# A graph network of five layers on one core: turned rows kept in DRAM for two attention stages, and a three-operand sum moved to TensorE

## The chip, the cores and the metric

The kernel runs on one core of a Trainium2 chip. The metric is the device time of one execution, in microseconds (us). The core has five engines that each run their own list of instructions in order: TensorE (PE in the profile), VectorE (DVE), ScalarE (ACT), GpSimd (POOL) and SyncE (SP, which here issues DMAs). They wait for each other by semaphores. Data lies in DRAM, is worked on in SBUF (128 partitions), and TensorE writes its results to the eight banks of PSUM.

## The reference

50,000 edges of a graph join rows of a table with 64 features. Four layers follow each other, each with a residual and a layer norm:

```
edge_index = jnp.stack([src, dst])
x = _layernorm(x + _L0_gnn_ref(x, edge_index, edge_weight, ...))    # TAG convolution, twice, five hops each
x = _layernorm(x + _L1_gnn_ref(x, edge_index, ...))                 # mean of neighbours, then attention (v2)
x = _layernorm(x + _L2_gnn_ref(x, edge_index, edge_weight1, ...))   # mean of neighbours with a root weight
x = _layernorm(x + _L3_gnn_ref(x, edge_index, ...))                 # attention (v1), dense
```

Three pieces matter for the change. The second convolution of the first layer ends in `leaky_relu(out + b, 0.01)`, where `out` is a sum over hops, and then the layer norm of the whole layer:

```
out = x @ W[0]
for k in range(1, K + 1):
    h = segment_sum(h[row] * norm[:, None], col)
    out = out + h @ W[k]
return out + b
```

Both attentions sum the features of an edge's source, weighted by softmax shares for four heads (`agg = segment_sum(x[src] * coef)`), put the four sums through a matrix, and add the row itself before the layer norm (the residual).

## The kernel before

**Tiling.** Only rows at which edges end are worked on. The 50,000 edges, sorted by their end, are 391 tiles of 128, in NG = 49 groups of eight tiles. A group is a 128x512 array: 128 partitions by eight tiles of 64 features. Sums over the edges of one end are running sums along the tiles, on VectorE. "Turned" is a group with features on the partitions, which four transposes on TensorE (L455 in `turn_tensor`) and a copy on ScalarE from PSUM to SBUF (L465 in `turn_scalar`) make; TensorE needs it so to multiply by weights.

**Stages.** They run one after the other: the hops of the first layer downward, the hops upward (k = 4 to 0), mean "h", the logits and softmax of v2, attend v2, mean "x3", the logits and softmax of v1, attend v1. The change touches five of them.

*Last upward hop (k = 0).* GpSimd gathers the rows of `u` by eight indirect DMAs a group (L812), into a ring of six group buffers. VectorE weights them (L847) and forms the running sums (L861, L874) in a ring of three. Then `x1_rows` does seven operations on a group, all on VectorE: sums + y (y is loaded from DRAM by SP), + the row of biases, the leaky ReLU as a max, + the input rows xc, the row sums, their scaling by -1/64, and the subtraction of the mean (L1515 to L1530). ScalarE squares (L1768); `x1_spread` sums the squares on VectorE (L1501); ScalarE takes the inverse root (L1770, L1772); `x1_scale` multiplies (L1506). VectorE's order is: spread of the group before, weighting and sums of this one, scale of the group before, `x1_rows` of this one. TensorE has nothing there but one small product at the end.

*Mean stages.* In three lanes, TensorE turns the group's own rows (into `xT`) and its mean (into `aT`), multiplies both, and SP stores the results. In mean "x3" the result, normalized, is written to `aT` again (L594), turned: it is x3, which attend v1 needs. In mean "h", `xT` is x1 turned, which attend v2 needs.

*Attend stages.* VectorE weights the source features for four heads (L2728), forms running sums of 128x256 for each tile (L2742) and weights the group's own rows (L2749). In three lanes, a chain of numbered steps per group does the rest: turn the raw rows to `xT` (T0: L455 and L465, steps 0 and 1), turn the heads in two halves q (`heads_tensor`, L2563 and L2564, into the lane's bank and one shared: PS[4], in v2 also PS[7]), copy them (ScalarE, L2582), multiply by the stacked head weights (L2571), in v1 add the centred residual (L2573), normalize (L531, L542, L540, L590), turn back and copy (L2619). In v2 SP stores the result; in v1 GpSimd scatters it to the output by eight indirect DMAs (L2700). SP loads the source features and the raw rows, two groups ahead, and stores the running sums.

**Order.** The order on each engine is written out by a small planner: every step of a lane's chain has a number, the lanes stand a third of the chain's length apart, and `Staggered` merges them by number. In the attend stages the chain has 25 steps in v2 and 15 in v1 (HD = 8 is the number of the step after the heads). VectorE takes the chain's steps at due times between its own operations.

## Time and profile before

| | us |
|---|---|
| median of three runs | 11137.98 (11134.2 to 11155.11) |
| the profiled execution | 11120.76 |
| its span | 11119.0 |
| last upward hop | 6577 to 7211 |
| mean "h" | 7214 to 7840 |
| attend v2 | 8590 to 9174 |
| mean "x3" | 9174 to 9830 |
| attend v1 | 10426 to 11119 |

Over the whole span GpSimd is busy for 6410.7 us (58%), TensorE for 5959.4 (54%), VectorE for 5348.6 (48%), ScalarE for 3227.7 (29%). These are averages over stages with different limits, so the stages are read one by one. Columns of the views are named with the first group of each below; "x" is a count, "idle before" the time for which the engine did nothing just ahead of such an instruction, and what follows an arrow is the work that ended that idle time.

### The profile page before, as it was taken

What the parts mean: (1) busy time and instruction counts of PE and PEld (TensorE: products, weight loads), DVE (VectorE), ACT (ScalarE), POOL (GpSimd) and SP (SyncE); (2) the same over time, 40 slices, a digit from 0 to 9 for tenths busy, and PEclk for the clock granted to TensorE, in tenths of its full rate; (3) what the DMA queues carried; (4) which work ended last, traced back from release to release, by engine and by line L of the source; (5) the groups of instructions that cost most, each with busy time, mean ns of one, the idle gap of its engine ahead of it and who ended that gap; (6) DMA issues with size and microseconds to landing.
All of it is one profiled execution on the core that took longest, in us unless ns stands there. A gap on an engine that the chain in (4) does not pass through costs nothing. (4 is left out here: it accounts for less than half of the span.)

```text
span 11119.0 us, 77459 instructions
## 1 busy us (share of the span) xinstructions
PE 5959.4 (54%) x19953; PEld 3127.0 (28%) x19953; DVE 5348.6 (48%) x14589; ACT 3227.7 (29%) x5537; POOL 6410.7 (58%) x6274
## 2 busy tenths in 40 slices
PE   1364546555556874555454510079686994620377
PEld 1352323222223432222121200034222652310254
DVE  2123444444444555645554657734335983430565
ACT  0002324333332323333232310024233772210233
POOL 6415666665765546666666667566563006657456
PEclk7556777777777987777676755589798996765798
DMA  5243322222225762222222222222232552222343
GB/s 156 62 50 100 99 82 86 87 82 91 72 87 156 219 187 71 91 71 88 74 82 71 92 72 68 71 56 67 62 65 59 187 163 55 65 53 51 92 132 102
DMA packets 1086302, 1021.92 MB, mean 92 GB/s; under 512 B 653551, under 2 KB 709245, under 8 KB 1073313
## 3 DMA queue, kind: packets, MB, share of 16 engines
q1 hardware_dynamic: 847422, 884.62, 25.6%
q0 software_dynamic: 200480, 130.29, 5.9%
q10 hardware_dynamic: 37955, 2.05, 0.4%
q8 instruction: 160, 2.62, 0.1%
q14 instruction: 285, 2.33, 0.1%
HBM read 494.44 MB, written 599.31 MB: 98 GB/s over the span
## 5 line engine op out<-in xcount | busy, mean ns | idle before, releaser
L812 POOL DMA_INDIRECT gathered<-u,place_of_source x1564 | 1615.4, 1033 | 851.2 <-issue 468.6
L812 POOL DMA_INDIRECT gathered<-hop,place_of_source x1564 | 1591.1, 1017 | 838.1 <-issue 474.8
L812 POOL DMA_INDIRECT gathered<-x,row_of_source x782 | 807.6, 1033 | 470.7 <-issue 257.5
L861 DVE SCALAR_TENSOR_TENSOR sums<-sums,same_as_before,weighted 128x64 f32<-128x64 f32 x3510 | 987.6, 281 | 161.3 <-remote 41.7
L531 PE MATMUL bank<-dense_tmp,mean 128*128 128x512 f32 x980 | 604.7, 734 | 464.2 <-remote 178.0
L874 DVE SCALAR_TENSOR_TENSOR first_node_sum<-sums,ends_first,first_node_sum 128x64 f32<-128x64 f32 x2786 | 778.0, 279 | 75.4 <-remote 30.1
L812 POOL DMA_INDIRECT gathered<-in_x_dram,dst_index x392 | 392.7, 1002 | 473.0 <-DMA xc<-gathered 348.2
L2700 POOL DMA_INDIRECT out_dram<-lane_out,node_to_write x392 | 392.4, 1001 | 358.4 <-ACT lane_out L2619 246.7
L812 POOL DMA_INDIRECT pair<-h_sage,row_of_source x391 | 399.1, 1021 | 305.3 <-issue 237.3
L812 POOL DMA_INDIRECT gathered<-y,place_of_source x391 | 404.2, 1034 | 269.6 <-issue 115.5
L812 POOL DMA_INDIRECT gathered<-x_with_place,src_index x391 | 398.0, 1018 | 228.7 <-issue 141.7
L812 POOL DMA_INDIRECT source_row<-x,row_of_source x391 | 401.9, 1028 | 190.9 <-issue 125.4
L847 DVE TENSOR_TENSOR weighted<-gathered,bank 128x512 f32<-128x512 f32 (+1 forms) x490 | 332.6, 679 | 224.0 <-DMA gathered<-hop,place_of_source 88.0
L835 PE MATMUL bank<-sums,goes_on_into 128*128 128x64 f32 x22 | 7.3, 435 | 800.0 <-DVE sums L861 800.0
L531 PEld LDWEIGHTS bank<-dense_tmp,mean 128*128 128x128 f32 x980 | 203.7, 229 | 824.5 <-issue 261.6
L531 PE MATMUL bank<-dense_a,center 128*128 128x512 f32 x588 | 394.2, 780 | 67.7 <-DVE dense_a L555 40.7
L2563 PE MATMUL bank<-ident,heads 128*128 128x128 f32 x1568 | 375.9, 284 | 79.5 <-ACT lane_gt L2582 32.3
L700 PE MATMUL bank<-dense_xT,w 128*128 128x512 f32 x196 | 173.0, 980 | 419.4 <-remote 259.3
L531 PE MATMUL bank<-dense_yT,bd_l 128*128 128x512 f32 x196 | 152.6, 871 | 453.1 <-DVE dense_out L516 330.8
L542 ACT ACTIVATE dense_tmp<-bank,eps_col 128x512 f32<-128x512 f32 x490 | 332.8, 679 | 203.7 <-remote 110.9
L2742 DVE SCALAR_TENSOR_TENSOR head_sums<-head_sums,same_as_before 128x256 f32<-128x256 f32 x780 | 379.6, 487 | 24.5
L1255 PE MATMUL bank<-conv_out,cat 128*128 128x16 f32 x992 | 210.4, 352 | 319.5 <-issue 319.5
(533 smaller groups left out, 14609.1 us busy)
## 6 DMA issues: line engine op xcount, KB each, us to landing
head_sums<-head_sums SPq DMA_DIRECT2D x98, 1024.0 KB
y<-conv_out SPq DMA_DIRECT2D x294, 256.0 KB
conv_out<-y SPq DMA_DIRECT2D x245, 256.0 KB
hop<-sums SPq DMA_DIRECT2D x196, 256.0 KB
turned<-rows_turned SPq DMA_DIRECT2D x196, 256.0 KB
cat<-turned SPq DMA_DIRECT2D x196, 256.0 KB
u<-conv_out SPq DMA_DIRECT2D x196, 256.0 KB
lane_raw<-x SPq DMA_DIRECT2D x196, 256.0 KB
```

The lines of the kernel that those rows point to most:

```text
L531: m = e.matmul(W.bank[l][b][:, :], w, W.b(v, l), start=i == 0, stop=i == len(pairs) - 1)
L542: m = e.activation(W.b(o, l), src_ap, func, bias=v[:, 0:1], scale=scale)
L700: e.matmul(W.bank[0][1][:, :], wts["w00"][:, 0, :], W.b("xT", 0), start=True, stop=True)
L812: return e.indirect_dma_start(out=into, out_offset=None, in_=tab, in_offset=bass.IndirectOffsetOnAxis(ap=index, axis=0), bounds_check=top, ...
L835: e.matmul(carried_b, link[:], s[:, K8 - 2, :], start=True, stop=True).then_inc(st.carried.handle, 1)
L847: e.tensor_tensor(weighted[g % 2][:, 0:n, :], st.rows_of(g), over(st.weight[:, cols], D), ALU.mult).then_inc(st.weighed.handle, 1)
L861: e.scalar_tensor_tensor(s[:, k, :], b, go[:, t:t + 1], m[:, k, :], ALU.mult, ALU.add).then_inc(st.summed.handle, 1)
L874: e.scalar_tensor_tensor(h, row_, flast[:, t:t + 1], h, ALU.mult, ALU.add).then_inc(st.headed.handle, 1)
L1255: i = e.matmul(PS[5 + m // 2 % 2][:, at_:at_ + 2 * K8], one_hot[m % 2][:, s_, :], values[m % 2][:, s_, :, :].rearrange("p v k -> p (v k)") ...
L2563: e.matmul(to, o[:, at_], ident[:], start=True, stop=False, is_transpose=True)
L2700: e.indirect_dma_start(out=out, out_offset=bass.IndirectOffsetOnAxis(ap=scat[:, t:t + 1], axis=0), in_=W.out[0][0][:, k * D:(k + 1) * D], ...
L2742: e.scalar_tensor_tensor(s[:, k, :], b, go[:, t:t + 1], s[:, k, :], ALU.mult, ALU.add).then_inc(summed.handle, 1)
```

## The change

Three parts.

**The last hop.** `x1_rows` has four operations in place of seven. TensorE adds the row of biases, y and the sums by three products with the identity matrix into one of two PSUM banks (`x1_add`), and ScalarE writes 0.01 times the result to SBUF (`x1_small`). VectorE takes the larger of the two, adds xc, takes the row sums, and subtracts the mean in one operation that scales too. `x1_rows` now works on the group before, spread and scale on the one before that.

```diff
+                e.wait_ge(*x1_scaled(g + 1))
                 e.wait_ge(*xc_in_got[g % 3](16 * (g // 3 + 1)))
-                e.tensor_tensor(v, sums[g % 3][:], y_in[g % 3], ALU.add).then_inc(x1v.handle, 1)
+                e.tensor_tensor(v, z, v, ALU.max).then_inc(x1v.handle, 1)
...
+            def x1_add(e, g):
+
+                z = PS[6 + g % 2][:, :]
+                if g >= 2:
+                    e.wait_ge(*x1v(4 * (g - 2) + 1))
+                e.wait_ge(*y_got[-1][g % 3](16 * (g // 3 + 1)))
+                e.matmul(z, ident[:], wts["b1_row"][:].rearrange("p (a d) -> p a d", a=1).to_broadcast([P, K8, D]), start=True, stop=False)
+                e.matmul(z, ident[:], y_in[g % 3].rearrange("p k d -> p (k d)"), start=False, stop=False)
+                e.wait_ge(*ups[-1].ended(g))
+                e.matmul(z, ident[:], sums[g % 3][:].rearrange("p k d -> p (k d)"), start=False, stop=True).then_inc(x1_added.handle, 1)
...
+                    def x1_small(g):
+                        e.wait_ge(*x1_added(g + 1))
+                        if g >= 2:
+                            e.wait_ge(*ups[-1].added(g - 1))
+                        e.activation(v_buf[g % 2], PS[6 + g % 2][:, :].rearrange("p (k d) -> p k d", d=D), ACT.Copy, scale=0.01
+                                     ).then_inc(x1_scaled.handle, 1)
+                    x1_small(0)
                     for g in range(NG):
-                        e.wait_ge(*x1v(7 * g + 7))
+                        if g + 1 < NG:
+                            x1_small(g + 1)
+                        e.wait_ge(*x1v(4 * g + 4))
                         e.activation(q_buf[g % 2], v_buf[g % 2], ACT.Square).then_inc(squared.handle, 1)
...
-                                e.wait_ge(*x1v(7 * (g - 3) + 4))
+                                e.wait_ge(*x1v(4 * (g - 3) + 2))
```

The last line is SP's, for the load of y. On VectorE one group of the last hop stood so before, from the scale of one group to the weighting of the next (`conv_out` is the work buffer, `root` the inverse root, `cat` the squares):

```order
L1506 TENSOR_TENSOR conv_out_1<-conv_out_1,root_1 128x512
L1515 TENSOR_TENSOR conv_out_1<-sums_1,conv_out_1 128x512
L1517 TENSOR_TENSOR conv_out_1<-conv_out_1,b_row 128x512
L1520 SCALAR_TENSOR_TENSOR conv_out_1<-conv_out_1 128x512
L1522 TENSOR_TENSOR conv_out_1<-conv_out_1 128x512
L1526 TENSOR_REDUCE mean_1<-conv_out_1 128x8
L1528 TENSOR_SCALAR mean_1<-mean_1 128x8
L1530 TENSOR_TENSOR conv_out_1<-conv_out_1,mean_1 128x512
L1501 TENSOR_REDUCE mean_1<-cat_1 128x8
L847 TENSOR_TENSOR weighted_1<-gathered_1,bank 128x512
```

And so now, on the same engine and at the same place (lines of the changed kernel; `bank` in the second row is TensorE's sum):

```order
L1520 TENSOR_TENSOR conv_out_1<-conv_out_1,root_1 128x512
L1527 TENSOR_TENSOR conv_out_1<-bank,conv_out_1 128x512
L1529 TENSOR_TENSOR conv_out_1<-conv_out_1 128x512
L1533 TENSOR_REDUCE mean_1<-conv_out_1 128x8
L1535 SCALAR_TENSOR_TENSOR conv_out_1<-mean_1,conv_out_1 128x512
L1515 TENSOR_REDUCE mean_1<-cat_1 128x8
L849 TENSOR_TENSOR weighted_1<-gathered_1,bank 128x512
```

Two operations of 128x512 and one of 128x8 are gone; the rest stand in the order of before.

**The mean stages.** Each stores its turned rows to a table `turned` in DRAM, 49 stores of 256 KB per stage, and ScalarE's copy into that buffer waits for the store of the lane's round before.

```diff
+            if kind == "h":
+                g = MEAN_LANES * r + W.place
+                yield W.n(r, 2)
+                e.wait_ge(*W.at(r, 0, 2))
+                e.dma_start(turned[g * P:(g + 1) * P, :], W.b("xT", 0)).then_inc(W.x_kept.handle, 16)
+            else:
+                g = MEAN_LANES * r + W.place
+                yield W.n(r, ROWS_OUT[kind])
+                e.wait_ge(*W.at(r, 0, ROWS_OUT[kind]))
+                e.dma_start(turned[(NG + g) * P:(NG + g + 1) * P, :], W.b("aT", 0)).then_inc(W.a_kept.handle, 16)
...
-            yield from turn_scalar(e, W, j, 0, "xT")
-            yield from turn_scalar(e, W, j, 2, "aT")
+            yield from turn_scalar(e, W, j, 0, "xT", W.x_kept)
+            yield from turn_scalar(e, W, j, 2, "aT", W.a_kept)
```

**The attend stages.** The turn T0 is gone, and the chain is two steps shorter (23 in v2, 13 in v1). v2 loads the turned x1 where it loaded the raw one. v1 needs both, the raw rows for VectorE and the turned ones for TensorE, so it has one more load of 256 KB a group. The raw rows are now loaded one group ahead instead of two.

```diff
-        HD = 8
+        HT, HD = 0, 6
...
-                    yield from turn_tensor(e, W, j, 0, piece(W, "raw1"), True)
-                    yield W.n(j, 2)
+                    yield W.n(j, HT)
+                    e.wait_ge(*(W.loaded[0] if v2 else mine_in[l])(16 * (j + 1)))
...
-                    yield from turn_scalar(e, W, j, 0, "xT")
...
+                        if v2:
+                            if g >= LANES:
+                                e.wait_ge(*at(g - LANES, HD + 8))
+                            e.dma_start(lanes[l].b("xT", 0), turned[g * P:(g + 1) * P, :]).then_inc(lanes[l].loaded[0].handle, 16)
+                            return
                         if g >= LANES:
                             e.wait_ge(*owned(g - LANES + 1))
-                            e.wait_ge(*at(g - LANES, 1))
-                        e.dma_start(raw[l], columns(x1 if v2 else tab, g, CB)[:, :, 0:D]).then_inc(lanes[l].loaded[0].handle, 16)
+                        e.dma_start(raw[l], columns(tab, g, CB)[:, :, 0:D]).then_inc(lanes[l].loaded[0].handle, 16)
+                        if g >= LANES:
+                            e.wait_ge(*at(g - LANES, HD))
+                        e.dma_start(lanes[l].b("xT", 0), turned[(NG + g) * P:(NG + g + 1) * P, :]).then_inc(mine_in[l].handle, 16)
...
-                        if g + 2 < NG:
-                            load_raw(g + 2)
+                        if 2 <= g and g + 1 < NG:
+                            load_raw(g + 1)
```

Since the planner sorts by step numbers, the order on TensorE moves in v1. From the last transpose of a group's second half to the first of the next heads it was, in one of two groups out of three:

```order
L2564 MATMUL bank<-ident,head_sums_2 128x128
L455 MATMUL bank<-ident,lane_raw_4 128x128 x4
L2571 MATMUL bank<-lane_gt_2,g_stack 128x512 x2
L2573 MATMUL bank<-lane_xT_4,center 128x512
L2563 MATMUL bank<-ident,heads_2 128x128
```

And now, in every group, 32 transposes (16 of a group's second half, 16 of the next one's first) stand together, then (TensorE, attend v1, the end of one such run to the start of the next):

```order
L2600 MATMUL bank<-ident,head_sums_2 128x128
L2607 MATMUL bank<-lane_gt_2,g_stack 128x512 x2
L2609 MATMUL bank<-lane_xT_4,center 128x512
L2607 MATMUL bank<-lane_gt_2,g_stack 128x512 x2
L455 MATMUL bank<-ident,lane_aT_4 128x128 x4
L533 MATMUL bank<-lane_tmp_3,mean 128x512
L2599 MATMUL bank<-ident,heads_2 128x128
```

The products of two groups, between which heads stood before, have moved together, and the turn of the raw rows is gone.

## Rows read from the trace of the kernel before

**Rows 1.** Busy times by stage: start:end length, then as named in the first line.

```profile
core 0: us, PE busy (x) PEld busy (x) DVE busy (x) ACT busy (x) POOL busy (x), PEclk, DMA share, GB/s
6577.00:7214.00 637.00, 0.69 (x2) 0.50 (x2) 466.34 (x1273) 55.80 (x147) 410.24 (x391) 0.50 0.22 68
7214.00:7840.00 626.00, 540.33 (x1812) 228.11 (x1813) 239.50 (x1065) 216.00 (x356) 405.02 (x391) 0.91 0.22 63
8590.00:9174.00 584.00, 542.46 (x2648) 338.63 (x2648) 533.16 (x687) 408.00 (x686) 1.12 (x2) 0.97 0.55 177
...
10426.00:11119.00 693.00, 520.83 (x2550) 338.71 (x2550) 444.36 (x588) 258.65 (x441) 393.45 (x393) 0.90 0.40 125
```

**Rows 2.** Groups by line, last upward hop: busy, mean ns, idle before and releasers.

```profile
line engine op names shapes xcount | busy us, mean ns | idle before us <-releasers
L812 POOL DMA_INDIRECT gathered<-u,place_of_source x389 | 408.2, 1049 | 159.8 <-issue 117.7 <-DVE weighted L847 42.1
...
L1768 ACT ACTIVATE cat<-conv_out 128x512 f32<-128x512 f32 x49 | 30.8, 629 | 615.2 <-DVE conv_out L1530 526.2 <-DVE mean L1528 61.8 <-DVE mean L1526 27.2
```

**Rows 3.** VectorE in order of time, one group of the last hop.

```profile
start us, us, engine line op out<-in xcount [idle before <-releaser]
6901.75 0.68 DVE L1506 TENSOR_TENSOR conv_out<-conv_out,root 128x512 f32<-128x512 f32 x1
...
6903.07 0.69 DVE L1517 TENSOR_TENSOR conv_out<-conv_out,b_row 128x512 f32<-128x512 f32 x1
6903.79 0.69 DVE L1520 SCALAR_TENSOR_TENSOR conv_out<-conv_out 128x512 f32<-128x512 f32 x1
...
6905.97 0.17 DVE L1528 TENSOR_SCALAR mean<-mean 128x8 f32<-128x8 f32 x1
...
6907.56 0.69 DVE L1501 TENSOR_REDUCE mean<-cat 128x8 f32<-128x512 f32 x1 [0.70 <-ACT cat L1768]
...
6912.09 0.68 DVE L1506 TENSOR_TENSOR conv_out<-conv_out,root 128x512 f32<-128x512 f32 x1
```

**Rows 4.** First and last gather of that hop, and VectorE's last instruction.

```profile
6577.54 0.99 POOL L812 DMA_INDIRECT gathered<-u,place_of_source  x1 [25.37 <-DMA u<-conv_out]
...
7146.91 0.99 POOL L812 DMA_INDIRECT gathered<-u,place_of_source  x1 [0.30 <-issue]
...
7210.09 0.69 DVE L1506 TENSOR_TENSOR conv_out<-conv_out,root 128x512 f32<-128x512 f32 x1 [0.61 <-ACT root L1772]
```

**Rows 5.** VectorE in order of time, attend v2.

```profile
8907.55 2.28 DVE L2749 TENSOR_TENSOR heads<-own_rows,logits 128x2048 f32<-128x2048 f32 x1
...
8918.80 2.29 DVE L2749 TENSOR_TENSOR heads<-own_rows,logits 128x2048 f32<-128x2048 f32 x1
```

**Rows 6.** TensorE in order of time, attend v1.

```profile
10800.62 0.60 PE L455 MATMUL bank<-ident,lane_raw 128*128 128x128 f32 x4
10801.06 1.88 PE L2571 MATMUL bank<-lane_gt,g_stack 128*128 128x512 f32 x4
10802.78 1.02 PE L2573 MATMUL bank<-lane_xT,center 128*128 128x512 f32 x2
10803.63 0.27 PE L2563 MATMUL bank<-ident,heads 128*128 128x128 f32 x1
```

**Rows 7.** Mean "x3" in order of time: one lane's aT written, and overwritten.

```profile
9454.29 0.68 DVE L594 TENSOR_TENSOR lane_aT<-bank,lane_tmp 128x512 f32<-128x512 f32 x1
...
9460.86 0.59 ACT L465 COPY lane_aT<-bank 128x512 f32<-128x512 f32 x1 [0.28 <-PE bank L455]
```

**Rows 8.** DMA issues: names, queue, kind, count, KB each, us to landing.

```profile
own_rows<-h_sage SPq DMA_DIRECT2D x49, 256.0 KB, 4.0
```

**Rows 9.** Groups by line, attend v1.

```profile
L2563 PE MATMUL bank<-ident,heads 128*128 128x128 f32 x784 | 195.1, 291 | 74.8 <-ACT lane_gt L2582 32.3 <-remote 21.9 <-PE bank L2564 11.3
```

**Rows 10.** VectorE in order of time, attend v1, two early groups and the last.

```profile
10434.54 2.28 DVE L2749 TENSOR_TENSOR heads<-lane_raw,bank 128x2048 f32<-128x2048 f32 x1
...
10443.10 2.28 DVE L2749 TENSOR_TENSOR heads<-lane_raw,bank 128x2048 f32<-128x2048 f32 x1
...
11048.78 2.28 DVE L2749 TENSOR_TENSOR heads<-lane_raw,bank 128x2048 f32<-128x2048 f32 x1
```

**Rows 11.** Waits, attend v1: us in total, times, longest.

```profile
engine line waited for: us in total, times, longest us
...
ACT lane_gt L2582 <- remote: 128.5, 42, 6.5
...
PE bank L2563 <- ACT lane_gt L2582: 32.3, 4, 10.9
```

More of the change, by code:

```diff
@@ L464, in turn_scalar @@
             e.wait_ge(*W.at(r, l, n + 1))
+            if kept is not None:
+                e.wait_ge(*kept(16 * r))
             e.copy(W.b(into, l), W.bank[l][0][:, :]).then_inc(W.chain[l].handle, 1)
@@ L1022, in means_sync @@
             stores_end(e, W)
+            e.wait_ge(*(W.x_kept if kind == "h" else W.a_kept)(16 * W.rounds))
     def means_tensor(e, st, lanes, kind):
@@ L1730, in _ @@
                     steps = late_steps(dense_tensor, e)
-                    for n, st in enumerate(ups):
+                    for n, st in enumerate(ups[:-1]):
                         for g in range(NG):
-                            if st.k:
-                                steps.to(late(n * NG + g - 0.2))
+                            steps.to(late(n * NG + g - 0.2))
                         carry_tensor(e, st, sums[(NG - 1) % 3])
                     steps.end()
+                    for W in dense:
+                        e.wait_ge(*W.at(W.rounds - 1, 0, DENSE_STEPS))
+                    for g in range(NG - 1):
+                        x1_add(e, g)
+                    carry_tensor(e, ups[-1], sums[(NG - 1) % 3])
+                    x1_add(e, NG - 1)
                 @block.scalar
@@ L2502, in attend @@
         got = [sem(f"features_loaded{i}", 16 * n) for i, n in enumerate(in_slots(LANES, lambda g: 1))]
-        mine_in = [sem(f"own_loaded{i}", 16 * n) for i, n in enumerate(in_slots(LANES, lambda g: 1))] if v2 else None
+        mine_in = [sem(f"own_loaded{i}", 16 * n) for i, n in enumerate(in_slots(LANES, lambda g: 1))]
         shared_ = sem("shares_in_bank", 0 if v2 else NG)
@@ L2546, in turned_in @@
             def turned_in(g):
-                return at(g, 6)
+                return at(g, HT + 4)
             def heads_tensor(e, W, g):
@@ L2767, in _ @@
                     last = (NG - 1) // LANES * STEPS + (NG - 1) % LANES * APART
-                    steps.to(due(NG - 1, 0.8) if v2 else last + 2)
+                    steps.to(due(NG - 1, 0.8) if v2 else last + HT)
                     e.wait_ge(*summed(T - 1))
-                    e.wait_ge(*at(NG - 1 - len(more), 7))
+                    e.wait_ge(*at(NG - 1 - len(more), HT + 5))
                     e.matmul(PS[4][:, 0:W4], link[:], S[(NG - 1) % NS][:, K8 - 2, :], start=True, stop=True).then_inc(carried.handle, 1)
```

56 lines of the change are left out of this document (27 added, 29 removed).

## The prediction, made before the changed kernel was run

> **What bounds the kernel now.** The program is a row of stages, one after the other on one core, so each edit is priced in the stage where it stands. I read the busy times stage by stage first [rows 1], then the rows by line [rows 2, 9], the order of time on single engines [rows 3 to 7, 10], the transfers [rows 8] and the waits [rows 11]. The profiled execution took 11120.76 us at a span of 11119.0; the median of the three runs, 11137.98, lies 17.2 above it. I sum against the execution and add 17.2 at the end. About 0.2%, 22 us, is what a measurement of this kernel can tell from no change.
>
> Five stages are touched. In the last upward hop (637 us) no engine is full: VectorE is busy for 466 us, GpSimd for 410 [rows 1]. Two paces explain it. GpSimd's own is 8 gathers a group at 1.049 us each and 117.7 / 383 = 0.307 us between them [rows 2], so 8 x 1.356 = 10.85 us; the 391 gathers need 530 us. VectorE's is 6912.09 - 6901.75 = 10.34 us, back to back but for one wait of 0.70 us for ScalarE's Square [rows 3]. VectorE is hardly faster than GpSimd: a lag that it picks up is worked off at half a microsecond a group. It does pick one up: GpSimd waited for its weighting 42.1 us in 6 places [rows 2], and after the last gather, at 7146.91, VectorE works on until 7210.78 [rows 4]. This tail of 64 us is six groups, as many as there are buffers, so the lag was at its limit when the gathers ended. The stage takes 25 us for a store (before the first gather, unchanged), 530 of gathers, 42 of waits and 64 of tail.
>
> In mean "h" TensorE is busy for 540 of 626 us [rows 1]. In attend v2 VectorE is full: 533 of 584 us [rows 1], one group every 8918.80 - 8907.55 = 11.25 us [rows 5]. In attend v1 nothing is: TensorE 521, VectorE 444, GpSimd 393 of 693 us [rows 1]. Its first groups come at VectorE's pace, 8.56 us apart, but the 48 steps from the first L2749 to the last take 11048.78 - 10434.54 = 614.2 us, 12.8 each [rows 10]. It is bound by hand-overs between TensorE, ScalarE and VectorE.
>
> **The last hop.** VectorE loses two operations of 128x512 (6903.79 - 6903.07 = 0.72 us each) and the scaling of the means (0.17, with its gap 0.20) [rows 3]; the sum, max, row sum and subtraction that stay are taken at today's prices, although one now reads PSUM. 10.34 - 1.64 = 8.70 us. The three sums go to TensorE. A 128x512 product of two passes takes 10803.63 - 10802.78 = 0.85 us in attend v1 at a clock that is mostly 2.4 GHz [rows 6]; TensorE is all but idle in the last hop, with a granted clock of 0.50 [rows 1], 1.2 GHz, so I take 1.7 us. Only the third product follows VectorE's sums: 1.7 and ScalarE's copy, 0.63 by its Square [rows 2], with some 0.3 of hand-overs, 2.6 us. It is hidden, as VectorE does scaling, max, addition, row sum and subtraction of the groups before in that time (0.60 + 0.72 + 0.73 + 0.72 + 0.69 = 3.5 us by the steps of rows 3) and wants the copy only a group later. ScalarE has the copy ahead of Square, so that without this cover of 0.9 us each further microsecond would delay Square, and VectorE with it. The y load on SP waits for the addition of three groups before, which is no later than today's.
>
> So VectorE, at 8.70, gets 2.15 us a group ahead of GpSimd's 10.85. A lag as of today is gone after 30 groups, and GpSimd's gathers end the stage: 6577.54 [rows 4] + 530 = 7108, then a last group. That is its spread, weighting and sums (6912.09 - 6907.56 = 4.5 us), the 2.6 above, rows (2.9) and the spread, root and scaling of two groups in turn (some 2 x 4): 18 us, with the landing of the last gather and what lag is left 23. End 7131 instead of 7211: **-80**. Bounds: -36, if the 42 us of waits return and only the tail shrinks, as 80 - 42 = 38 less 2; and -105, if gathers go at the median of 0.997 us, as 391 x 0.052 = 20 more, and nothing of the lag is left. I stay at -80, since the 2.15 us of reserve per group stand against a stall that built up within some groups; the mean of 1.049 already holds the gathers that VectorE's traffic draws out.
>
> **The stores.** Each mean stage gets 49 stores of 256 KB, and ScalarE's turning copy waits for the one of the round before. In mean "h" the buffer is reused a round of three groups later, some 38 us (3 x 626 / 49). In mean "x3" it is nearer: aT is written by 9454.29 + 0.68 = 9454.97 and overwritten by ScalarE's copy for the lane's next group at 9460.86, 5.9 us later [rows 7], the nearest of the distances. A load of the same size lands in 4.0 us [rows 8]; the row for a store is lacking. Nothing waits unless a store takes 1.9 us longer than that load; at twice its time ScalarE comes 8.0 - 5.9 = 2.1 us late in the nearest places, and if a third of the 49 groups paid that, it were +34. The store's issue stands ahead of the table's store on SP, which has nothing else to do there but loads a round ahead. The 16 DMA engines are busy to 0.22 in mean "h" [rows 1]. In sum **0**.
>
> **Attend v2.** Gone are four transposes and a copy per group. TensorE gets them off in 10801.06 - 10800.62 = 0.44 us [rows 6]: 49 x 0.44 = 22 us if TensorE sets the pace. It does not: VectorE's cadence has no hole [rows 5]. I take **0**, with -22 and +10 (a first load that comes late, as 2 x 4.0 us and a hand-over) for the range. By TensorE's 542 busy of 584 us [rows 1] alone one would take the 22. The Trainium skill, Perfetto Trace Analysis, section Identifying the Most-Contended Engine, advises against it: TensorE's headroom is judged by its weight loads' busy share, not by its matmuls'. That share is 338.63 / 584 = 58% here, and by it too the saving is 0.
>
> SP loads the turned x1 of group g behind a wait for a late step of group g-3. Behind it in SP's queue is the store of the next group's sums, four buffers deep, so that a wait of a few microseconds costs nothing.
>
> **Attend v1.** The turn goes, 0.44 us on TensorE and 0.59 on ScalarE a group, and a second load comes (49 x 256 KB, DMA share now 0.40 [rows 1]); both are issued when the sums of the group before are done, which leaves over 8 us (a VectorE group) for 4.0 of landing. TensorE is on the path most of the time: -49 x 0.44 = -22. The heads of a group are also no longer behind a turn that waits for a load or ScalarE; TensorE stood idle ahead of L2563 for 74.8 us in all [rows 9]. But the planned order changes with 13 steps in place of 15. Today the head transposes of one group come right behind those of the group before in every third group only; elsewhere a product or turn lies between. In the new order it is every group. As all groups share bank PS[4], the next one's transposes wait there for ScalarE's copy of the last. That makes 33 new places (two thirds of 49). The ideal price is 0.18 + 0.59 + 0.18 = 0.95 us (two hand-overs and a copy): 33 x 0.95 = +31. Against this half of the 74.8 go, say -39, since half of today's places with a gap lose it. Sum -22 + 31 - 39 = **-30**. It is the weakest term. Bounds: no group can go faster than GpSimd's 8 scatters at 1.00 us (393.45 / 393 [rows 1]) and 0.31 between, as with the gathers: 10.5, so (12.8 - 10.5) x 48 = -110; and upward the last rival below.
>
> Sum: -80 + 0 + 0 - 30 = -110; 11120.8 - 110 + 17.2 = 11028, **11030 us**.
>
> **The rivals.**
> *Attend v1 at its pace.* The waits of VectorE on the normalization and of ScalarE on TensorE, 128.5 us in 42 places without a shown releaser [rows 11], hang on today's uneven order, and the even one frees them. Then v1 gives up to -110, and 11138 - 80 - 110 = 10948. For it: 8.56 us does occur between groups [rows 10]. Against: nothing shows what releases these 42.
>
> *Attend v1 unchanged.* The new places eat what the turn gave: 11138 - 80 = 11058; with the low bound of the hop 11138 - 36 = 11102.
>
> *The last hop does not do what it says.* If the third product and copy take more than 3.5 us on the slow clock, Square comes late by the rest, and from 1.64 late VectorE is at 10.34 again. Lag and tail stay. 11138 - 30 = 11108, or 11138 - 22 = 11116 with only the turn won.
>
> *Slower.* A place where one group's transposes follow on another's costs not 0.95 but what the wait of TensorE for ScalarE's copy before L2563 costs today, 32.3 / 4 = 8.1 us [rows 11]. 33 x 8.1 = 267; less the 61 for turn and gaps and 80 of the hop it is +126: 11264. It decides from (61 + 80 + 22) / 33 = 4.9 us per place. For it speaks the 10.9 us of the longest; against it that such waits are four only, though every third group has the place.
>
> *Attend v2 wins its 22 us:* 11006, within the forecast's own range.
>
> **How the numbers follow.** Forecast (10990 to 11050) 0.42; v1 at its pace (10935 to 10990) 0.2; v1 unchanged (11050 to 11110) 0.23; hop without gain (about 11110 to 11150) 0.08; slower (over 11160) 0.07. Faster by over 0.2% (below 11116): 0.86, within 0.2%: 0.07, slower: 0.07. The range, 10935 to 11105, leaves out the last two cases.
>
> **What the profile after would show.** The last hop some 80 us shorter, its last gather near 7108 and VectorE done within 25 us of it; VectorE's group there with holes, and GpSimd's waits for L849 (L847 today) near none. Mean stages at 626 and 656 us, attend v2 at 584, within 10. Attend v1 near 660 us, with one regular distance of about 12 between groups instead of a pattern of three. I am wrong if VectorE's group in the last hop stays over 10 us, if ScalarE's turning copies wait for a store, or if TensorE's idle time ahead of the heads (L2599 then) grows beyond 75 us.

## The result, and the profile after

The changed kernel takes 11291.38 us (median of ten runs, 11259.67 to 11323.9) against 11124.07 for the kernel before in the same comparison (11092.03 to 11177.9): ratio 1.0149, 95% interval 1.0128 to 1.0169. It is slower, and lies outside the predicted range of 10935 to 11105. The profiled execution of it took 11326.5 us at a span of 11324.8.

Where the 205.8 us between the two profiled spans lie, I read from the first and the last instruction of each stage. Ahead of the last hop the trace is 29.3 us later (first gather at 6606.84, at 6577.54 before [rows 4]), where nothing was changed. The last hop, from its first gather to the first of mean "h", is 2.9 shorter; mean "h", from its first gather to the first of the next stage, is 34.7 longer (668.3 in place of 633.6). In attend v2 the 48 distances between VectorE's own-rows weightings, from the first to the last, take 686.6 us in place of 531.1: **+155.5**. Those of attend v1 take 627.7 in place of 614.2: +13.5. The rest is -24.4. So one stage holds three quarters of the difference, and it is one that the prediction priced at nothing.

Busy times by stage of the changed kernel (start:end length, then as named in the first line; the stages are last hop, mean "h", attend v2, mean "x3", attend v1; before: [rows 1]):

```profile
core 0: us, PE busy (x) PEld busy (x) DVE busy (x) ACT busy (x) POOL busy (x), PEclk, DMA share, GB/s
6604.00:7240.00 636.00, 254.38 (x296) 84.44 (x296) 396.74 (x1127) 84.96 (x196) 398.10 (x391) 0.62 0.22 69
7240.00:7905.00 665.00, 554.74 (x1822) 232.29 (x1822) 241.25 (x1070) 217.85 (x357) 405.30 (x391) 0.90 0.26 79
8640.00:9380.00 740.00, 587.64 (x2452) 358.43 (x2452) 541.87 (x689) 386.70 (x638) 1.00 (x1) 0.88 0.45 140
9380.00:10033.00 653.00, 360.17 (x1178) 202.09 (x1178) 297.69 (x1126) 174.38 (x294) 403.91 (x391) 0.74 0.27 80
10625.00:11325.00 700.00, 506.79 (x2354) 340.77 (x2354) 447.74 (x591) 235.83 (x393) 391.50 (x393) 0.86 0.47 142
```

In the last hop VectorE has lost 466.34 - 396.74 = 69.6 us of work, and the stage is as long as it was. In attend v2 VectorE works 542 us, as before, in a stage 156 us longer: it has become an engine that waits. TensorE waits there too, and its granted clock falls from 0.97 to 0.88.

**Attend v2.** VectorE in order of time, two groups of the changed kernel (start, us, engine, line, operation; in brackets the idle time before it and what ended it; before: [rows 5]):

```profile
9013.70 2.29 DVE L2792 TENSOR_TENSOR heads<-own_rows,logits 128x2048 f32<-128x2048 f32 x1
9017.93 0.75 DVE L594 SCALAR_TENSOR_TENSOR lane_a<-lane_a,v_gamma,lane_tmp 128x512 f32<-128x512 f32 x1 [1.95 <-ACT lane_tmp L542]
9019.17 0.75 DVE L592 SCALAR_TENSOR_TENSOR lane_aT<-bank,v_cbeta,lane_tmp 128x512 f32<-128x512 f32 x1 [0.49 <-ACT lane_tmp L542]
9022.40 0.75 DVE L551 SCALAR_TENSOR_TENSOR lane_a<-lane_a,v_nbeta,lane_xT 128x512 f32<-128x512 f32 x1 [2.47 <-ACT lane_b L544]
9023.07 2.29 DVE L2771 TENSOR_TENSOR head_sums<-features,logits 128x2048 f32<-128x2048 f32 x1
9025.27 0.68 DVE L551 SCALAR_TENSOR_TENSOR lane_a<-lane_b,lane_a 128x512 f32<-128x512 f32 x1
9025.87 4.12 DVE L2785 SCALAR_TENSOR_TENSOR head_sums<-head_sums,same_as_before 128x256 f32<-128x256 f32 x8
9029.91 2.28 DVE L2792 TENSOR_TENSOR heads<-own_rows,logits 128x2048 f32<-128x2048 f32 x1
...
9044.81 2.28 DVE L2792 TENSOR_TENSOR heads<-own_rows,logits 128x2048 f32<-128x2048 f32 x1
```

The groups stand 16.2 and 14.9 us apart, where they stood 11.25 apart without a hole. The largest hole, 2.47 us, is a wait for ScalarE's exponent (L544, into `lane_b`). ScalarE in the same microseconds:

```profile
9018.51 0.63 ACT L542 ACTIVATE lane_tmp<-lane_tmp 128x512 f32<-128x512 f32 x1
9020.28 0.59 ACT L2618 COPY lane_gt<-bank 128x512 f32<-128x512 f32 x1 [1.14 <-PE bank L2600]
9021.16 0.59 ACT L2618 COPY lane_gt<-bank 128x512 f32<-128x512 f32 x1 [0.29 <-PE bank L2600]
9021.64 0.72 ACT L544 ACTIVATE lane_b<-lane_a,v_beta 128x512 f32<-128x512 f32 x1
```

The exponent's input comes from VectorE's L594, which ends at 9018.68. ScalarE could start it at 9019.1, when its own L542 is done. But two copies of another lane's heads now stand ahead of it in ScalarE's order, and the first waits 1.14 us for TensorE's transposes (L2600). So the exponent starts 2.5 us late. Before, the same three stood the other way round (ScalarE of the kernel before; the exponent is its L542, the copies L2582):

```profile
8910.53 0.72 ACT L542 ACTIVATE lane_b<-lane_a,v_beta 128x512 f32<-128x512 f32 x1 [0.53 <-DVE lane_a L592]
8911.16 0.57 ACT L2582 COPY lane_gt<-bank 128x512 f32<-128x512 f32 x1
8912.01 0.58 ACT L2582 COPY lane_gt<-bank 128x512 f32<-128x512 f32 x1 [0.29 <-PE bank L2564]
```

The planner's numbers say why. In v2 the exponent was step 14 of its chain, and the second pair of copies of the next lane step 6, a third of 25 later: 6 + 8.33 = 14.33, just behind 14. Both moved down by two, but the lanes' distance shrank with the chain, to 23 / 3 = 7.67. Now the copies are at 4 + 7.67 = 11.67, just ahead of the exponent's 12.

The waits of attend v2 in the changed kernel (engine, line, what it waited for: us in total, times, longest):

```profile
PE bank L533 <- DVE lane_a L551: 124.7, 49, 3.8
DVE lane_a L551 <- ACT lane_b L544: 108.0, 47, 2.5
DVE lane_a L594 <- ACT lane_tmp L542: 45.0, 31, 5.2
```

The wait for the exponent comes in 47 of 49 groups. In the rows it closes a ring: the exponent waits for TensorE's head transposes, VectorE's L551 for the exponent, and TensorE's next product (L533), which stands ahead of further heads, for L551.

**The last hop.** VectorE in order of time, first in a slow stretch, then after the gathers have ended (before: [rows 3]):

```profile
6691.73 0.28 DVE L876 SCALAR_TENSOR_TENSOR first_node_sum<-sums,ends_first,first_node_sum 128x64 f32<-128x64 f32 x1 [1.17 <-remote]
6693.06 0.28 DVE L863 SCALAR_TENSOR_TENSOR sums<-sums,same_as_before,weighted 128x64 f32<-128x64 f32 x1 [1.05 <-remote]
6694.53 0.28 DVE L876 SCALAR_TENSOR_TENSOR first_node_sum<-sums,ends_first,first_node_sum 128x64 f32<-128x64 f32 x1 [1.18 <-remote]
...
6700.93 0.69 DVE L1527 TENSOR_TENSOR conv_out<-bank,conv_out 128x512 f32<-128x512 f32 x1
6707.07 0.69 DVE L1529 TENSOR_TENSOR conv_out<-conv_out 128x512 f32<-128x512 f32 x1 [5.45 <-remote]
...
7206.52 0.28 DVE L863 SCALAR_TENSOR_TENSOR sums<-sums,same_as_before,weighted 128x64 f32<-128x64 f32 x1
7206.72 0.28 DVE L876 SCALAR_TENSOR_TENSOR first_node_sum<-sums,ends_first,first_node_sum 128x64 f32<-128x64 f32 x1
7206.91 0.69 DVE L1520 TENSOR_TENSOR conv_out<-conv_out,root 128x512 f32<-128x512 f32 x1
...
7215.58 0.68 DVE L1520 TENSOR_TENSOR conv_out<-conv_out,root 128x512 f32<-128x512 f32 x1
...
7236.51 0.69 DVE L1520 TENSOR_TENSOR conv_out<-conv_out,root 128x512 f32<-128x512 f32 x1 [0.61 <-ACT root L1802]
```

At the end a group takes 7215.58 - 7206.91 = 8.67 us; the prediction had 8.70. In the slow stretch the same instruction of 0.28 us comes 1.33 to 1.47 us after the one before, in place of 0.20. It waits for VectorE's own previous result, over a microsecond, and the profile names no releaser ("remote" means another core or an unknown queue; there is no other core here). In before and after alike such stretches come: from weighting to weighting the fifth to seventh group take 21.9, 35.7 and 33.2 us before, and 18.6, 32.2 and 32.2 now. GpSimd meanwhile goes on at its pace:

```profile
6691.27 1.00 POOL L814 DMA_INDIRECT gathered<-u,place_of_source  x1 [0.30 <-issue]
6692.57 1.00 POOL L814 DMA_INDIRECT gathered<-u,place_of_source  x1 [0.30 <-issue]
...
7176.87 1.00 POOL L814 DMA_INDIRECT gathered<-u,place_of_source  x1 [0.30 <-issue]
```

Its last gather is at 7176.87, 570.0 us after its first (569.4 before), and VectorE is done 60 us later (64 before). GpSimd waited for the weighting, that is for a free buffer, longer than before (58.4 us against 42.1 [rows 2]), where the prediction had near none:

```profile
L814 POOL DMA_INDIRECT gathered<-u,place_of_source x391 | 398.1, 1018 | 210.3 <-issue 114.5 <-DVE weighted L849 58.4 <-DMA u<-conv_out 37.4
```

The lag can be counted from the starts of gathers and weightings. From the eighth weighting to the last before the gathers end, GpSimd stands 5.6 to 6.0 groups ahead of VectorE before the change, and 5.4 to 6.0 after it, of six buffers. In the changed kernel VectorE gains some half a group on GpSimd in two or three clean groups of 8.7 to 9.0 us; slower groups of up to 18.5 us follow, and clean ones come back when the ring is full and GpSimd has waited. So what the shorter group gains is given back each time.

**Attend v1.** Groups by line, and waits, of TensorE and ScalarE (before: [rows 9, 11]):

```profile
L2599 PE MATMUL bank<-ident,heads 128*128 128x128 f32 x784 | 212.0, 307 | 172.2 <-ACT lane_gt L2618 73.0 <-remote 68.4 <-DVE heads L2792 29.2
```

```profile
ACT lane_gt L2618 <- remote: 175.8, 67, 6.0
PE bank L2599 <- ACT lane_gt L2618: 73.0, 33, 7.4
```

The new back-to-back places show: 33 waits of TensorE for the copy, where there were 4. (The prediction counted 33 new places out of 49; that the number of waits is the same is chance.) TensorE's idle time ahead of the heads grew from 74.8 to 172.2 us.

### The profile page after: what moved, and what is told of

It is laid out like the page before. It is cut to its first block and busy times, and to the rows that moved or that the text cites. A ratio compares the mean times of both kernels' runs of the same rounds, so it can differ in the third digit from the quotient of the medians.

```text
span 11324.8 us, 77178 instructions
## 1 busy us (share of the span) xinstructions
PE 6265.9 (55%) x19855; PEld 3231.4 (29%) x19855; DVE 5284.6 (47%) x14442; ACT 3212.2 (28%) x5488; POOL 6418.0 (57%) x6274
## 5 line engine op out<-in xcount | busy, mean ns | idle before, releaser
L533 PE MATMUL bank<-dense_tmp,mean 128*128 128x512 f32 x980 | 621.3, 751 | 489.7 <-remote 200.0
L2599 PE MATMUL bank<-ident,heads 128*128 128x128 f32 x1568 | 427.3, 309 | 203.2 <-ACT lane_gt L2618 73.0
L533 PEld LDWEIGHTS bank<-dense_tmp,mean 128*128 128x128 f32 x980 | 204.8, 231 | 858.1 <-ACT dense_tmp L542 321.1
L533 PE MATMUL bank<-dense_a,center 128*128 128x512 f32 x588 | 402.4, 794 | 62.1 <-DVE dense_a L551 28.2
L2600 PE MATMUL bank<-ident,head_sums 128*128 128x128 f32 x1568 | 421.3, 305 | 0.0
L533 PE MATMUL bank<-dense_yT,bd_l 128*128 128x512 f32 x196 | 154.4, 880 | 453.8 <-DVE dense_out L518 268.7
L544 ACT ACTIVATE dense_tmp<-bank,eps_col 128x512 f32<-128x512 f32 x490 | 332.9, 679 | 216.5 <-remote 127.6
```

The lines of the kernel that those rows point to most:

```text
L533: m = e.matmul(W.bank[l][b][:, :], w, W.b(v, l), start=i == 0, stop=i == len(pairs) - 1)
L544: m = e.activation(W.b(o, l), src_ap, func, bias=v[:, 0:1], scale=scale)
L2599: e.matmul(to, o[:, at_], ident[:], start=True, stop=False, is_transpose=True)
L2600: m = e.matmul(to, s[:, at_], ident[:], start=False, stop=True, is_transpose=True)
```

## The experiments

My theory from these rows: the shift of the planner's numbers makes v2 slow, through ScalarE; and the last hop is not held by VectorE's work but by late hand-overs beside GpSimd's gathers, so that work taken from VectorE buys waiting. The rivals: the new loads and stores slow v2 or the mean stages; TensorE's order does it; the hop's gain is eaten by TensorE's products. Beside each result stands the kernel before, run on the same chip.

**1. The parts apart.** First the last hop alone, on the kernel before: `x1_rows`, `x1_add`, `x1_small` and the order around them as in the change, nothing else.

```diff
-                e.tensor_tensor(v, sums[g % 3][:], y_in[g % 3], ALU.add).then_inc(x1v.handle, 1)
+                e.tensor_tensor(v, z, v, ALU.max).then_inc(x1v.handle, 1)
...
+                        x1_add(e, g)
```

> Only the last upward hop is changed; the mean and attention stages are those of before. Theory A (hand-overs that come late while GpSimd gathers set this stage, and they hit the shorter VectorE group as they hit the longer one): the hop stays at 633 us within 10, first gather to VectorE's last instruction, with a clean VectorE group of 8.66 us and stalls of 3 to 20 us between; the whole is the same as before within 0.3%. Theory B (VectorE's operations per group set it): the hop is some 80 us shorter, the whole 0.7% faster. Mean h stays at 634 us in both.

Measured: 11152.4 us against 11144.0, ratio 0.9999 (0.9975 to 1.0024). The hop change is worth nothing in time. VectorE is busy for 397 us there as in the changed kernel, and first gather to mean "h" takes 635.4 us (before 636.6). So theory A's figures for the hop came, and theory B's 80 us did not.

Then the rest alone: stores, loads, no turn, new steps, and the last hop as before.

```diff
-        HD = 8
+        HT, HD = 0, 6
...
+                e.dma_start(turned[g * P:(g + 1) * P, :], W.b("xT", 0)).then_inc(W.x_kept.handle, 16)
```

> The last hop is that of before; turned rows are stored by the mean stages and loaded by both attention stages, with the shorter chains of 23 and 13 steps. If the whole loss lies in these parts: 1.4 to 1.6% slower than before, attend v2 with its softmax (from VectorE's last running maximum to the next stage's first gather) near 742 us against 592, mean h near 660 against 634. If the last hop had its own share of the loss, 1% or less.

Measured: 11288.71, ratio 1.0127 (1.0086 to 1.0169). Within the intervals the whole loss is on this side; attend v2's 48 distances take 689.3 us.

**2. The step numbers.** The whole change, but the attend stages count their steps as if the turn were still there, so that the lanes stand as before.

```diff
-        APART = STEPS / LANES
+        APART = (STEPS + 2) / LANES
...
+                W.n = lambda r, n: r * (STEPS + 2) + n + 2
```

> All of the change, but the two attention stages keep the step numbers of before (25 and 15), so that every engine's order there is that of before with the turn left out; the turned loads stay. Order theory (the shorter chain put ScalarE's exponent behind the copies of the heads, and VectorE waits for it in each group): attend v2 is back at VectorE's pace of 11.2 us a group, the stage 150 us shorter than in the changed kernel, the whole 1.2 to 1.5% faster than the changed one and within 0.5% of before. Load theory (turned rows come late behind SP's new waits): attend v2 stays at 14 to 15 us a group and the whole 1.5% slower than before.

Measured: 11169.49, ratio 1.0027 (1.0004 to 1.0051). Attend v2 is back at 531.2 us, 11.07 a group, with the turned loads and without the turn. So neither the loads nor the missing turn cost anything in v2, and neither gives anything: it is the numbers. About 30 us stay over the kernel before, which lie in no one stage of this trace. In every kept trace with the old order the 48 distances take 531.1 to 531.2 us, so this stage hardly drifts.

**3. The stores alone.** Stores in the mean stages and the wait for them; nothing reads the table, and the hop is as before.

```diff
-            yield from turn_scalar(e, W, j, 0, "xT")
+            yield from turn_scalar(e, W, j, 0, "xT", W.x_kept)
```

> Kernel of before with the 98 extra stores of turned rows in the mean stages, which nobody reads. If the stores cost what mean h was longer in the changed kernel (668 against 634 us from its first gather to the next stage's): about 30 us in mean h, 0 in mean x3, the whole 0.3% slower. If that was drift between executions: no difference over 0.2% and mean h at 634.

Measured: 11144.28, ratio 1.0003 (0.9981 to 1.0025). Mean "h" takes 652.2 us there, and 647.2 in the kernel of the hop alone, which has no stores; so neither expectation came as written. The whole has no cost beyond the interval, which is -21 to +28 us. In mean "h" the kept traces with six groups of lead take 630.1 to 647.2 us without the stores (three traces) and 645.5 to 668.3 with them (seven). Much of the 34.7 us is therefore drift between executions, but a cost of the stores of some 15 us there is not excluded.

**4. Which engine's order.** In the changed kernel, v2 alone, one engine gets the numbers of before: ScalarE in the first, TensorE in the second.

```diff
+                W.n = lambda r, n: r * (STEPS + 2) + n + 2 if kept_order[0] else r * STEPS + n
...
+                    kept_order[0] = v2
```

> The changed kernel, where in attend v2 ScalarE alone has the order of before (its exponent ahead of the two copies of the heads); TensorE and VectorE keep the new order. If the exponent's place is the cause: v2 falls from 14.3 to below 12 us a group. If it is TensorE's order (heads between the centring product and the mean product, so that one group's normalization waits for the next group's sums): v2 stays above 13.5.

> The changed kernel, where in attend v2 TensorE alone has the order of before (the mean product right behind the centring product); ScalarE and VectorE keep the new order. If TensorE's order is the cause: v2 falls from 14.3 to below 12 us a group; if ScalarE's is: it stays above 13.5; if each holds a part, both kernels land between.

Measured, one execution each beside 11141.18: with ScalarE's old order 11170.29 and 11.56 us a group in v2; with TensorE's 11286.52 and 14.47. ScalarE's order is the cause: it alone brings back 686.6 - 554.7 = 131.9 of the 155.5 us. VectorE in order of time with ScalarE's old order:

```profile
8881.46 2.28 DVE L2797 TENSOR_TENSOR heads<-own_rows,logits 128x2048 f32<-128x2048 f32 x1
8884.11 0.75 DVE L594 SCALAR_TENSOR_TENSOR lane_a<-lane_a,v_gamma,lane_tmp 128x512 f32<-128x512 f32 x1 [0.37 <-ACT lane_tmp L542]
8884.78 0.75 DVE L592 SCALAR_TENSOR_TENSOR lane_aT<-bank,v_cbeta,lane_tmp 128x512 f32<-128x512 f32 x1
8885.66 0.75 DVE L551 SCALAR_TENSOR_TENSOR lane_a<-lane_a,v_nbeta,lane_xT 128x512 f32<-128x512 f32 x1
...
8893.17 2.28 DVE L2797 TENSOR_TENSOR heads<-own_rows,logits 128x2048 f32<-128x2048 f32 x1
```

The hole before the first L551 is gone. Of the 23.6 us that remain over the kernel before (0.49 a group), 16.7 are waits such as the 0.37 us before L594. TensorE's clock is not the cause but follows the waiting: over the 48 groups the granted clock is 0.99 before, 0.89 in the changed kernel, 0.88 with TensorE's old order, and 0.99 again with ScalarE's alone.

**5. Without GpSimd's DMAs.** In the last hop SP loads plain pieces of 32 KB, and in v1 SP stores plain pieces, in place of GpSimd's gathers and scatters; on the changed kernel, and on the one before.

```diff
+                                e.dma_start(ring[g % RING][:, k, 0:D], st.table[t * P:(t + 1) * P, :]).then_inc(st.gathered[g % RING].handle, 16)
...
+                        if st is not ups[-1]:
+                            stage_gpsimd(e, st)
```

> The changed kernel, but GpSimd does nothing in two stages: in the last upward hop SP loads rows in table order by plain DMAs of the same 32 KB in place of GpSimd's gathers, and in attend v1 SP stores the result rows by plain DMAs to another table in place of the scatters (the output is then not written, and the hop's sums are of other rows). Theory late hand-overs (semaphores between the engines arrive up to several us late while GpSimd issues indirect DMAs): no stalls, VectorE's groups in the hop 8.7 us throughout, the 49 in 425 to 450 us in place of 634; attend v1 at 9.9 to 10.5 us a group in place of 13.1. Rival (VectorE's hand-overs are late because of the DMA bytes, or by its own order): groups of the hop still 11 to 12 us on average and v1 at 12 to 13.

> The same two replacements in the kernel of before (the output is not written, the hop's sums are of other rows). Theory late hand-overs: VectorE's groups in the hop 10.3 us throughout, the 49 in 505 to 525 us, so that the change of the hop would be worth 80 us without GpSimd's gathers; attend v1 at 9.3 to 10 us a group in place of 12.8. Rival: 12 us and 12 to 13 us as today.

Measured, one execution each beside 11141.18: 10919.47 for the changed kernel and 10802.76 for the one before. VectorE's weighting in the last hop, changed kernel, then the one before:

```profile
6759.30 0.68 DVE L849 TENSOR_TENSOR weighted<-gathered,bank 128x512 f32<-128x512 f32 x1
6767.96 0.68 DVE L849 TENSOR_TENSOR weighted<-gathered,bank 128x512 f32<-128x512 f32 x1
```

```profile
6782.14 0.68 DVE L847 TENSOR_TENSOR weighted<-gathered,bank 128x512 f32<-128x512 f32 x1
6792.47 0.68 DVE L847 TENSOR_TENSOR weighted<-gathered,bank 128x512 f32<-128x512 f32 x1
6802.80 0.68 DVE L847 TENSOR_TENSOR weighted<-gathered,bank 128x512 f32<-128x512 f32 x1
```

8.66 us a group against 10.33, group after group; from the first weighting to the last scaling the hop takes 439.2 us against 518.0. Here the edit gives 78.8 us. With GpSimd's gathers the two took 618.2 and 621.1. TensorE's products are hidden, then, at a granted clock of 0.69 (0.62 beside the gathers), nearer to the lower of its two levels, and what eats the gain is bound to the gathers. The same in v1: a group takes 9.99 us in the changed kernel and 9.79 in the one before, in place of 13.08 and 12.80, and ScalarE's waits without a releaser are gone. Two other things changed with it in v1: the granted clock over the 48 groups rose to 0.99 in both kernels (from 0.88 and 0.92), and the pace of GpSimd's own scatters, 10.5 us a group in the prediction's bound, no longer counts. TensorE ahead of the heads, changed kernel, then the one before:

```profile
L2614 PE MATMUL bank<-ident,heads 128*128 128x128 f32 x784 | 179.5, 276 | 70.3 <-ACT lane_gt L2633 39.8 <-DVE heads L2811 28.0 <-DVE head_sums L2804 1.8
```

```profile
L2578 PE MATMUL bank<-ident,heads 128*128 128x128 f32 x784 | 179.3, 276 | 18.6 <-ACT lane_gt L2597 12.3 <-DVE heads L2768 3.9 <-DVE head_sums L2761 0.9
```

So undisturbed a new place costs about (39.8 - 12.3) / 33 = 0.83 us of TensorE's idle time.

**6. GpSimd held back.** If lag piles up while GpSimd runs ahead, a smaller lead should shorten the tails. In all gathering stages GpSimd now keeps at most two groups ahead of VectorE in place of six (three in the second kernel). Both have the hop's part of the change and no other.

```diff
-            if g >= RING and st.weight is None:
-                e.wait_ge(*st.summed((g - RING + 1) * K8))
-            elif g >= RING:
-                e.wait_ge(*st.weighed(g - RING + 1))
+            if g >= 2 and st.weight is None:
+                e.wait_ge(*st.summed((g - 2 + 1) * K8))
+            elif g >= 2:
+                e.wait_ge(*st.weighed(g - 2 + 1))
```

> The kernel with the last hop alone changed, but in all stages that gather for running sums (the ten hops and both mean stages) GpSimd may be only two groups ahead of VectorE's weighting, in place of six; nothing else. Theory (VectorE's hand-overs stay late as long as GpSimd issues without a pause, and get prompt again when it has to pause): an episode ends after some 10 us of lag and not after 60, and the tail behind the last gather is two groups at most: the last hop takes some 560 to 600 us in place of 634 from its first gather to VectorE's end, the other hops alike, the whole 3 to 5% faster than before. Rival (late hand-overs come whatever GpSimd does, and the buffers hide them): the hop gets longer than 634 us, as GpSimd waits more often, and the whole is slower.

> The same with three groups ahead. By the first theory the hop lies between the one with two groups and today's 634 us, near 580 to 610, and the tail behind the last gather near 30 us; by the rival it is longer than 634 us.

Measured, one execution each beside 11134.59: 10883.34 at two, 10979.83 at three. That is 2.3% and 1.4% faster, under the 3 to 5% expected. In the last hop the lead of two takes 603.9 us from the first gather to VectorE's end, against 632.1 in the first experiment. The longest group falls from 32.2 to 21.4 us, as the theory has it. But slow groups keep coming, and the gathers take 570.5 us in place of 573.7: nearly all of the gain is the tail behind the last gather (33.4 in place of 58.4). To time it, and to see whether the hop's part helps now, the same lead of two on the kernel before alone, and once more with the hop's part (the expectations call the kernel with the hop's part and a lead of two e9, and the kernel before with that lead e11):

> The kernel of before with one edit: in the stages that gather for running sums GpSimd may be two groups ahead of VectorE, not six. If the bounded lead alone brings what e9 brought: 2 to 2.5% faster than before. If it needs the last hop's shorter VectorE group: that hop stays near 640 us, the whole still over 1.5% faster, as the other stages gain. If e9 was one lucky look: within 0.5% of before.

> The kernel of e9 again (last hop changed, lead of two groups), timed in rounds beside e11. If the change of the hop pays once GpSimd's lead is bounded, it is 0.1 to 0.5% faster than e11; if VectorE's stalls make up for whatever its group saves, the two agree within 0.2%.

Measured: 11035.4 against 11280.75 on that chip, ratio 0.9778 (0.9732 to 0.9825), and 11042.87, ratio 0.9796 (0.9754 to 0.9838). The short lead alone is 2.2% faster than the kernel before; with the hop's part it is 2.0%, the two agree within 0.1%, and no gain of the hop's part shows. A part of where it comes from: GpSimd's gathers of `u`, all four stages, kernel before, then with the lead of two (busy, mean ns of one, idle before and its releasers):

```profile
L812 POOL DMA_INDIRECT gathered<-u,place_of_source x1564 | 1615.4, 1033 | 851.2 <-issue 468.6 <-DVE weighted L847 270.5 <-DMA u<-conv_out 110.0
```

```profile
L812 POOL DMA_INDIRECT gathered<-u,place_of_source x1564 | 1624.4, 1039 | 827.8 <-issue 463.5 <-DVE weighted L847 320.1 <-DMA u<-conv_out 44.2
```

GpSimd waits 50 us longer for VectorE and 66 less for the last store of the stage before, which is the tail that VectorE still has to work off when the gathers have ended. In the last hop the tail fell from 67.2 us to 27.2, and gathers plus tail from 636.6 to 611.7. These are two traces from two chips, whose spans differ by 56 us where the medians on one chip differ by 245, so they show one place and not its share of the 2.2%.

## Why the prediction was wrong

**Attend v2, "0": the step that failed.** The working read "VectorE's cadence has no hole" as a property of the stage, and it was one of an order that the change moved. The term priced the removed turn and a late first load, and nothing for the shift from 25 to 23 steps. That shift was priced in v1 alone, where 33 new places were counted on TensorE. In v2 it swapped ScalarE's exponent with two copies, 14 against 14.33 becoming 12 against 11.67, and cost 155.5 us where the upper bound was +10. The second and the fourth experiment show it: old numbers give 11.07 us a group, ScalarE's order alone 11.56, TensorE's alone 14.47. What was said of the turn itself held: gone from v2 in the second experiment, it gave nothing. The Trainium skill, Perfetto Trace Analysis, section Identifying the Most-Contended Engine, has TensorE's headroom judged by its weight loads and not by its matmuls' busy share. The weight loads' share was 58% before, and the second experiment agrees that TensorE had room: without the turn the 48 groups of the stage take 531.2 us in place of 531.1. VectorE's share fell from 91% to 73% with the same work, which marks waiting.

**The last hop, -80: work right, pace wrong.** A clean group came out at 8.67 us, against 8.70 predicted. That the edit gives 78.8 us without GpSimd's gathers confirms this price of the work, some 1.65 us for each of the groups; that the forecast has the same figure is chance, as its 80 was worked out from the time at which the gathers end. The hop came out 2.9 us shorter in the changed kernel and 1.2 in the first experiment. The step that failed is that VectorE "gets 2.15 us a group ahead of GpSimd" and that a lag "is gone after 30 groups". It took the 10.34 us of one clean group for VectorE's pace throughout. Before, 48 groups took 12.7 us in the mean from weighting to weighting, so that some 2.4 a group were waits. With the shorter group the mean is 12.5: VectorE worked 69.6 us less in the stage and stood idle 68.6 us more (239.3 in place of 170.7), and the lag stayed at 5.4 to 6.0 groups until the gathers ended. The low bound of -36 rested on the same thought. The reserve "against a stall that built up within some groups" was named and not measured: the longest distances between VectorE's weightings would have shown it.

**The rival "the last hop does not do what it says"** had nearly the right result for this term (no gain) and the wrong cause: the third product and the copy are hidden, as forecast.

**The stores, 0:** not contradicted. Alone they give a ratio of 1.0003, with an interval of -21 to +28 us.

**Attend v1, -30:** not shown, and no loss either. In this pair of traces the 48 groups take 13.5 us more and the end behind them 11.6 less. But the same code drifts more than that: as before, v1's 48 groups take 614.2, 641.9 and 631.3 us (the kernel before, the hop alone, the stores alone), and as changed 627.7, 620.4, 613.6 and 625.1 (the changed kernel, the rest alone, the two of the fourth experiment). The second mean is 7.4 us lower, while the first three differ among themselves by up to 27.7. The pattern of three did become one distance, but this shows only without GpSimd's scatters (10.2 us each, against 9.2, 9.2, 11.5). There the 48 groups take 479.7 us in place of 470.0, so that undisturbed the change of v1 costs some 10 us. The 33 places were priced about right, 0.83 us undisturbed for the 0.95 taken. The step of this term that failed is the -39 for gaps: TensorE's idle time ahead of the heads, from which the gaps were to come off, grew from 74.8 us (81.2 and 105.8 in the two other traces) to 172.2 (157.7 to 168.0 in the three others), past the 75 that the prediction named as its sign. As the stage did not grow with it, that idle time did not set the pace either. The slower rival ended nearest to the time measured, 11264, but its mechanism, 8.1 us a place, is not what happened: here it was 73.0 / 33 = 2.2 us.

**Drift.** The stretch ahead of the last hop, where nothing was changed (29.3 us), and much of mean "h" (34.7) make the traces' difference larger than the ratio of 1.0149, which is 166 us.

## What to carry to other kernels

When a planner sorts by step numbers, taking steps out of a chain changes every merge: compute the order of all engines in every stage that the numbers reach, and look at the pairs that stood less than a step apart, even where the work removed is off the path. "No hole" on an engine holds for the order it was read in. And before work is taken off an engine that lags, compare its clean group with its mean group; where the mean is far longer, find what the late hand-overs go with first. A stage whose time drifts by 28 us between traces of the same code, as v1 does, can't be judged by one pair of traces.

## What the hardware showed that I had not expected

Hand-overs of several engines come late, in stretches, while GpSimd issues indirect DMAs: VectorE's to itself by 1.05 to 1.18 us in the slow stretch, where there is no wait at all once the gathers have ended; TensorE's and ScalarE's too, as the waits without a releaser in v1 show, which vanish when SP does the transfers. In v1 the difference is (12.80 - 9.79) x 48 = 144 us of the kernel before; how much of it is the higher granted clock (0.99 for 0.92) or the scatters' own pace was not tried apart. The durations of the instructions themselves do not change (0.28 us in both stretches), and the DMA engines are busy to 0.22 in the last hop with the late hand-overs, and to 0.38 without them in the fifth experiment (changed kernel), so it is not their load. The Trainium skill, SBUF — State Buffer, section SBUF: two separate sides, warns of the other direction: VectorE, in a mode that takes the port pair it shares with GpSimd, can lock GpSimd out of writing descriptors, so that its DMAs starve. In these rows GpSimd keeps its 1.00 and 0.30 us, and the others are late. What holds the hand-overs up is not settled here. The experiment without GpSimd's DMAs took away indirect access and GpSimd's part together, and the two were not tried apart; nor is it known why the stalls come in stretches and not throughout: clean groups of 8.7 us also occur while gathers follow each other at 1.00 and 0.30 us.
